# A graph and attention layer on one core: other iteration lags for the stages of the counting and projection phase

**Profiler page.** How to read it: one execution, slowest core, us unless ns; L and a number is a source line. 1 busy time by engine, 2 the same in 40 slices (tenths; PEclk the granted TensorE clock), 3 DMA queues, 4 the chain that set the end, 5 groups by cost and what they waited for, 6 DMA issues and landing times. The chain is left out here.

```text
span 5181.8 us, 65499 instructions
## 1 busy us (share of the span) xinstructions
PE 3716.0 (72%) x20724; PEld 3222.9 (62%) x20724; DVE 1847.2 (36%) x5362; ACT 1466.2 (28%) x3684; POOL 3721.5 (72%) x3855
## 2 busy tenths in 40 slices
PE   5877787666676666665677764488768867787896
PEld 4666676555555555554556543387658767677786
DVE  6632223444444444442444321123212312222443
ACT  2531111222222222221222200044324423333332
POOL 1137777777777777776777777777777777777786
PEclk7878887666666666665666655599869878888998
DMA  3433333332323333233233223366636655666886
GB/s 107 125 100 105 109 105 88 89 87 85 91 85 89 87 87 89 85 91 103 80 89 93 82 73 91 105 182 191 181 116 190 195 150 174 188 177 189 236 219 178
DMA packets 494615, 646.32 MB, mean 125 GB/s; under 512 B 130888, under 2 KB 403559, under 8 KB 493895
## 3 DMA queue, kind: packets, MB, share of 16 engines
q1 hardware_dynamic: 336580, 372.13, 24.2%
q0 software_dynamic: 157696, 269.98, 19.1%
HBM read 474.54 MB, written 166.74 MB: 124 GB/s over the span
## 5 line engine op out<-in xcount | busy, mean ns | idle before, releaser
L651 POOL DMA_INDIRECT gathered_rows<-g_table,idx x3328 | 3164.7, 951 | 1019.6 <-issue 1012.8
L670 PE MATMUL bank<-onehot,gathered_rows 128*128 128x80 f32 x6656 | 1559.6, 344 | 1197.9 <-DMA gathered_rows<-g_table,idx 1168.9
L670 PEld LDWEIGHTS bank<-onehot,gathered_rows 128*128 128x128 f32 x6656 | 1266.1, 244 | 1543.3 <-DMA gathered_rows<-g_table,idx 989.8
L714 DVE TENSOR_TENSOR aggT<-aggT,bank 128x80 f32 x416 | 98.9, 238 | 1191.1 <-PE bank L670 1181.6
L1780 PE MATMUL bank<-nodes,aggT 128*125 x1984 | 507.2, 401 | 20.9 <-ACT aggT L1833 13.7
L1780 PEld LDWEIGHTS bank<-nodes,aggT 128*125 128x125 f32 x1984 | 374.3, 199 | 74.4 <-issue 25.0
L1833 ACT ACTIVATE aggT<-bank,work 128x125 f32<-128x125 f32 x992 | 280.8, 369 | 374.8 <-PE bank L1795 314.2
L1795 PE MATMUL bank<-work,aggT 128*128 128x125 f32 x1984 | 293.8, 310 | 35.7 <-ACT aggT L1833 35.4
L1946 POOL DMA_INDIRECT onehot<-expert_out_rows,slots x200 | 257.3, 1286 | 77.2 <-issue 56.6
L691 DVE TENSOR_TENSOR onehot<-bank,dstT 128x1280 f32<-128x1280 f32 x208 | 308.4, 1483 | 0.2 <-issue 0.2
L1795 PEld LDWEIGHTS bank<-work,aggT 128*128 128x128 f32 x1984 | 281.4, 225 | 40.5 <-issue 38.0
(11 more groups left out here) (185 smaller groups left out, 4894.4 us busy)
## 6 DMA issues: line engine op xcount, KB each, us to landing
gathered_rows<-g_table,idx POOLq DMA_INDIRECT x3328, 2.5
aggT<-in_ffn_W SPq DMA_DIRECT2D x100, 512.0 KB
nodes<-in_ffn_W SPq DMA_DIRECT2D x91, 512.0 KB
expert_in_rows<-zeros SPq DMA_DIRECT2D x124, 250.0 KB
work<-expert_in_rows SPq DMA_DIRECT2D x124, 224.0 KB
expert_out_rows<-aggT SPq DMA_DIRECT2D x124, 224.0 KB
xnT_tiles<-gathered_rows SPq DMA_DIRECT2D x50, 250.0 KB, 3.0
more<-xnT_tiles SPq DMA_DIRECT2D x100, 125.0 KB, 2.1
```

Source lines behind the costliest of these rows:

```text
L651: nc.gpsimd.indirect_dma_start(self.rows[:, k, :], None, table, bass.IndirectOffsetOnAxis(ap=idx[par][:, e:e + 1], axis=0)).then_inc(got[k ...
L670: mm = nc.tensor.matmul(window[w][:, 0:SPAN], self.rows[:, k, :], onehot[par][:, e, :], start=(e % WIN == 0), stop=(e % WIN == WIN - 1))
```

**Timings so far.**

- time, median of 3 runs: 5168.74 us (5159.77 to 5170.03)
- profiled execution: 5183.51 us, span 5181.8 us
- granted TensorE clock, whole span: 0.747
- counting and projection phase: from about 46 us to 334 us of the span
- busy in 200 to 280 us: TensorE 62.01 us, VectorE 52.62 us, ScalarE 44.57 us, GpSimd 18.18 us
- DMA share in 200 to 280 us: 0.47, 133 GB/s

**Computes.**

```
xn = layernorm(x)                                   # x: 12500 x 256
s, d = src + loops, dst + loops                     # 212,500 edges given, one more loop per node added here
deg  = segment_sum(ones, d);  dinv = rsqrt(deg)
h    = xn @ W1                                      # 256 -> 128, first graph convolution
out  = segment_sum(h[s] * dinv[s] * dinv[d], d) + b1
# relu, a second convolution, linear attention on xn, and a top-2-of-8 expert layer follow
```

**Patch.** The lags of the stages, and the order of ScalarE's stages in an iteration, are other ones. Nothing is computed otherwise, and all buffers and their numbers stay. Lags before and after: statistics and `inverse` 3 and 1, `norm` 4 and 2, `turned` 4 and 3, `keep_turned` 5 and 4, `project` 5 and 5, and the scaling (`log_of_degrees`, `inverse_roots`, `keep_g1`) 6 and 6. ScalarE's order was log, inverse, roots, norm, keep_g1, keep_turned; it is inverse, norm, keep_turned, log, roots, keep_g1.

```diff
@@ -404,8 +404,8 @@
         s = {k: self.sem("p1_" + k) for k in (
             "stats", "var", "ln", "rstd", "scaled", "shift", "xn", "xn_turned", "xnT", "h", "lnd", "dinv", "g1", "hot", "counted",
             "added", "cleared")}
-        RX, RT, BEHIND, SUMS = 4, 3, 3, 2
-        assert 2 * (BEHIND + SUMS) > LAG + 3
+        RX, RT, STATS, NORM, TURN, KEEP, PROJECT, SCALE = 4, 3, 1, 2, 3, 4, 5, 6
+        assert 2 * PROJECT > LAG + 3
         x_in = [self.sem(f"p1_x_in{b}") for b in range(RX)]
         xT_st = [self.sem(f"p1_xnT_stored{b}") for b in range(RT)]
         g_st = self.sem("p1_g1_stored")
@@ -423,7 +423,7 @@
         CLEAR = 10
 
         def iterations(*stages):
-            for i in range(NP + BEHIND + SUMS + 8):
+            for i in range(NP + SCALE + 4):
                 for lag, count, stage in stages:
                     if 0 <= i - lag < count:
                         stage(i - lag)
@@ -493,7 +493,7 @@
                         add(2 * i + h - 2)
 
                 dve.sem_inc(s["added"], 1)
-                iterations((BEHIND, NP, stats), (0, HALF + 1, lambda i: count(i, 0)), (BEHIND, NP, aggregated),
+                iterations((STATS, NP, stats), (0, HALF + 1, lambda i: count(i, 0)), (STATS, NP, aggregated),
                            (0, HALF + 1, lambda i: count(i, 1)))
                 dve.wait_ge(s["added"], self.NW + 1)
 
@@ -561,8 +561,8 @@
                                                   self.gW1[:, k, :], start=(k == 0), stop=(k == 1))
                     mm.then_inc(s["h"], 1)
 
-                iterations((0, HALF, lambda i: counts(2 * i)), (BEHIND + 1, NP, turned),
-                           (0, HALF, lambda i: counts(2 * i + 1)), (BEHIND + SUMS, NP, project))
+                iterations((0, HALF, lambda i: counts(2 * i)), (TURN, NP, turned),
+                           (0, HALF, lambda i: counts(2 * i + 1)), (PROJECT, NP, project))
 
             @block.scalar
             def _(act):
@@ -609,9 +609,8 @@
                                              hbank[m % 2][0:P, b * F:(b + 1) * F], ACT.Copy,
                                              scale=self.dinv[:, 2 * m + b:2 * m + b + 1]).then_inc(s["g1"], 1)
 
-                kept = BEHIND + SUMS + 1
-                iterations((kept, NP, log_of_degrees), (BEHIND, NP, inverse), (kept, NP, inverse_roots),
-                           (BEHIND + 1, NP, norm), (kept, NP, keep_g1), (BEHIND + 2, NP, keep_turned))
+                iterations((STATS, NP, inverse), (NORM, NP, norm), (KEEP, NP, keep_turned),
+                           (SCALE, NP, log_of_degrees), (SCALE, NP, inverse_roots), (SCALE, NP, keep_g1))
                 act.wait_ge(s["g1"], self.NT)
```

**Effect.** Faster: a run takes 1.7% less time than it did.

The changed kernel takes 5088.23 us (median of 4 runs, 5084.4 to 5091.16) against 5169.39 us (5159.77 to 5176.7): ratio 0.9834, 95% interval 0.9819 to 0.9848, that is 81 us less. The profiled execution took 5084.4 us, its span is 5082.6 us; the one before took 5183.51 us, longer than each of the timed runs of that kernel, so the two traces differ by 99 us, more than the medians do. Of these 99 us the phase accounts for 94: its last scaling (`keep_g1`) begins at 234.8 us of the span and not at 328.7 us, while its first begins at 68.9 us (67.7 us before).

The account below looks back on a forecast made before the run. TensorE was taken to bound the phase before and after, at 3.61 us per iteration once its wait goes. 49.5 - 5 + 2 = 46 us saved gave 5122 us, 5100 to 5142 us in 8 of 10 cases.

Parts of the forecast that it names:

- the ring: Counting and projection phase: ScalarE starts when the product ends, TensorE needs its norm; 1.16 us wait of 4.77 us per iteration.
- The wait found and said to go: Counting and projection phase: TensorE's wait for the normalised pair, 49.5 us in 49 of 50 iterations, goes; TensorE stays bound.
- The sum, 46 us: Whole phase: 49.5 us of wait, less 5 us, plus 2 us, makes the phase 46 us shorter.
- its clock term: Clock in the phase, called the main uncertainty: gain nears 80 us at full clock, shrinks to 20 us at mostly half.
- 5 us given back to VectorE: Phase iterations: VectorE at 3.47 us is near TensorE's 3.61 us, so about 0.1 us is lost in each of 50.
- 2 us from the last iterations: End of the phase, where no counting hides the wait for norm: about 2 us more gained.
- full clock throughout: Case for the phase: if the denser phase is granted full clock all through, the gain nears 80 us.
- The ring at full clock: Phase iterations: 1.16 us of 4.77 us is TensorE's wait; 49.5 us over the phase, less 5 us for VectorE.
- ScalarE at some 3.1 us, hidden: Phase iteration: ScalarE needs 2.74 us, perhaps 0.4 us more as small steps no longer overlap, below TensorE's 3.61 us.
- The rival, a denser stream held at half clock through the phase: Some 50 phase iterations of about 5.8 us, kernel 5185 us; slower by over 0.2% had chance 0.02.

**Why the prediction was right on the ring and wrong on the size.**

**The cause.** In the kernel before, ScalarE began an iteration when the product of the iteration before had ended, and both things that TensorE needed to reach its next product stood behind that: the normalised pair for the transpose, and, at the end of ScalarE's list, the copy of the transposed pair for the product. So each iteration waited for the one before it, in a ring from TensorE to ScalarE and back. TensorE waited 1.16 us of 4.77 us at full clock. The change takes both out of that ring, and the iteration is 3.53 us with TensorE never waiting. Two moves do all of it that can be measured: with statistics and norm one iteration ahead, and ScalarE's copy put first, the kernel took 5081.8 us, the ratio to before being 0.983 as with the full change. With norm ahead alone TensorE waited 0.88 us for the copy in a 4.49 us iteration, and the kernel took 5134.0 us.

**The wait found and said to go: right.** The forecast read a wait of 49.5 us over the phase, took it to be on the path because the phase ends in a barrier, and said that TensorE stays the bound. The trace after shows no wait of its matmuls from 68 to 215 us, and the end of the phase moved with it.

**The sum, 46 us against 81 us measured: wrong, and its clock term is the step that failed.** The sum was the wait of 49.5 us, less 5 us given back to VectorE, and 2 us from the last iterations; it had no term for the clock, which was left as in the kernel before. But that kernel's phase had a mean clock of 0.84 from 70 to 270 us, with stretches at the lower of the two levels (1.2 GHz, a granted clock of 0.50), in which an iteration was 7.02 us long: the ring holds TensorE's transposes, one count and the product, and from the start of the transposes to the end of the product they took 2.92 us at full clock and 5.17 us at half. After the change the clock was 1.00 (2.4 GHz) in every stretch from 65 to 235 us. With the ring left whole and only its wait filled with small products, the clock was 1.00 too, the iteration still 4.77 us, and the kernel took 5144.5 us against 5167.9 us: the clock is worth 23 us (17 to 34 us by the interval of the ratio). The forecast did name full clock throughout as a case that gains nearly 80 us, but put it outside its range of 5100 to 5142 us instead of in the middle.

**The ring at full clock was put too low as well.** It is (4.77 - 3.53) x 46 steps = 57 us, those from the first product to the last that has counts beside it, where the forecast had 49.5 - 5 = 44.5 us. The 49.5 us were summed over a trace in which the iterations at half clock show a wait of only 0.69 us, and nothing was given back. The last three iterations, without counts, were put at 2 us and gave more: their products took 14.6 us in the trace before, at half clock for the most part, and 5.2 us after. Between the kernel with the filled wait and the one with the two moves alone, both at full clock in the steady part, are 5144.5 - 5081.8 = 63 us; to the first measurement of the full change, 5088.2 us, it is 56 us. In the two traces the parts are 57 us of ring, 27 us of clock and 9 us at the end, together the 94 us by which the phase ended earlier to within 1 us. That is more than the 81 us of the medians, since the traced execution of the kernel before was a slow one.

**5 us given back to VectorE: wrong.** VectorE was put at 3.47 us per iteration, so near to TensorE's 3.61 us that some waiting was expected. It waited 2.4 us in 147 us, and for TensorE, not the other way round. With four unused statistics more per iteration, which held VectorE back by 1.32 us, the iteration of the changed kernel became 4.58 us, so VectorE's own need was 3.26 us; with five it was 4.91 us and 1.64 us, which gives 3.27 us. The 3.47 us were an iteration less its two waits, and VectorE does the same work in 0.2 us less when the next instruction is ready before the last one has ended: the statistics took 1.39 us, and what followed them began 1.32 us after their start.

**ScalarE at some 3.1 us, hidden: right.** It was busy 135.7 us of 160 us from 65 to 225 us, 3.0 us per iteration, and TensorE's matmuls had no wait for it from 68 to 215 us.

**The rival, a denser stream held at half clock through the phase: did not happen.** TensorE, busy without a break, was granted full clock from 65 to 225 us. The rival's 5.8 us per iteration at half clock was low, too: in the kernel before TensorE was 86% busy there in iterations of 7.02 us, which makes 6.0 us, and 7.02 us less its wait of 0.69 us makes 6.3 us.

**Why the clock fell before is only half settled.** Twenty small products in the pause cured it with everything else left in place, so what TensorE does there matters. The Trainium skill says in "TensorE: Matmul & The Clock Gate", section "What's actually happening", that the throttled state is the default and that activity releases it; the kernel with its wait filled agrees, with 0.84 turned into 1.00. But pauses of 0.88 us in 4.49 us, of 0.86 us in 4.58 us, and of 1.19 us in 4.91 us all ran at full clock in the steady part, while the kernel before, with 1.16 us in 4.77 us, had stretches at half clock and others, as from 205 to 245 us, at full clock with the same iteration. The third of them left TensorE busy for no more of the time (7.5 us of 10, against 7.57 in a full-clock stretch of the kernel before). The pause of the kernel before stands right in front of the transposes; in the three others the wait for the copy stands before the product, and the one for VectorE before a count. Whether that place, the length of the iteration or the kind of work beside the pause decides was not tried.

**What to carry to other kernels.**

In a pipeline by lags, follow the order of each engine's list too: a stage that depends on nothing recent is still late when it stands behind one that waits, and a ring can have a second link that shows only when the first is cut (4.49 us, then 3.53 us). When TensorE waits in a phase whose granted clock is under 1, price the removal twice, once as the wait and once as the iterations at half clock brought back to full; here these were 57 us and 23 us. Two moves, norm ahead and the copy first, got all of the gain that can be measured, so a test of the two suspected links alone is worth its run before all lags are redrawn.

**What the runs showed of the hardware that was not expected.**

- Small products whose results nobody uses, put where TensorE waited, made the kernel faster by 23 us (ratio 0.9951) by the granted clock alone.
- The changed kernel with five unused statistics more per iteration on VectorE left TensorE busy 150.25 us of 200 at a granted clock of 0.99. The kernel before, as busy at full clock (7.57 us of 10), was granted 0.84 over the same 200 us. They differ in where the pause stands and in the length of the iteration (4.91 us and 4.77 us). The busy share alone didn't foretell the clock.
- The kernel before spread from 5146.87 to 5179.0 us in 13 runs on one chip, the one with the five statistics beside it from 5147.96 to 5156.51 us in 10. A number of half-clock stretches that differs from run to run would do that at 2.25 us per iteration (7.02 - 4.77). The granted clock over the whole span points the same way, 0.754 in the shortest of the 13 runs and 0.747 in the longest, but only one execution of the kernel before has a trace, so where the clock fell in the others stays a guess.
